# Two attention blocks in one Trainium2 launch: the division by the softmax sums of heads 0 to 5 goes from VectorE to ScalarE and GpSimd

## The chip, the cores and the metric

The kernel runs on the 8 cores of one Trainium2 chip, one image of the batch on each core, with no traffic between cores. The metric is the device time in microseconds of the slowest core. A core has TensorE (matmuls; its weight loads are shown apart as PEld), VectorE (DVE in the profile), ScalarE (ACT), GpSimd (POOL) and SyncE (SP), which issues most transfers. TensorE writes to PSUM, eight banks of 128 partitions by 512 fp32 numbers. The other engines work on SBUF, and VectorE and ScalarE on PSUM too.

## What is computed

Two layers of the same form: group norm, attention with 8 heads of width 64 over 1024 positions, an output projection and the residual.

```python
x_norm = _group_norm(x, norm_w, norm_b)
qkv = jnp.einsum('bchw,oc->bohw', x_norm, qkv_w) + qkv_b[None, :, None, None]
q, k, v = (qkv[:, 0], qkv[:, 1], qkv[:, 2])
attn = jnp.einsum('bhdi,bhdj->bhij', q * scale, k)
attn = jax.nn.softmax(attn, axis=-1)
out = jnp.einsum('bhij,bhdj->bhdi', attn, v)
out = jnp.einsum('bchw,oc->bohw', out, proj_w) + proj_b[None, :, None, None]
return x + out
```

The channels are C = 512 and an image is 32 by 32. The second layer lays out its projection weights in another order and is otherwise the same. The kernel leaves the softmax undivided until the values are summed: a head's output is divided by the sums of its exponentials (multiplied with their reciprocals) as the last step.

## The kernel before

A core keeps its image in SBUF as 4 tiles of 128 channels by 1024 positions. Each layer begins with the group norm and the projections of the first heads, then runs heads 0 to 7 one after the other, and ends with the output projection. Numbers called h_hi and h_lo, w_hi and w_lo and so on are the high and low parts of fp32 values for matmuls in a reduced format.

**A head** has 8 steps, one for each tile j of 128 keys. In a step TensorE makes two score banks of 128 keys by 512 queries (lines 1080 and 1085), ScalarE takes the exponentials of both (line 649) into one of five buffers `probs`, and TensorE multiplies them with the values (line 1095) into the output bank of the head, O0 for even heads, O1 for odd ones. The output of the first 512 queries stands in partitions 0 to 63 of the bank, that of the others in 64 to 127. Values lag: steps 1, 3, 5 and 7 do those of two and one steps before, so that tile 7 of head h is done in step 1 of head h + 1. The score banks are three, so a score bank is free again when the exponentials three before are done.

**Beside it**, TensorE fills three work banks in turn with what later heads need, at places listed in `EVEN_STEPS`, `ODD_STEPS` and `LAST_STEPS`: M is a bank of scores of the next head, whose maxima VectorE takes (line 714), Q and K are projections of the next pair of heads (in odd heads), R a row of maxima, D the denominators of the head before. A bank is filled again only when the engine that reads it is done with its last filling.

**The denominators.** The sum over the eight `probs` tiles is made by VectorE for tiles 0 and 1 (`sum_dve`, line 835) and by GpSimd for tiles 2 to 7 (`sum_pool`, line 530), one add for each tile. When tile 7 is added, TensorE sums over the partitions (D, line 1011), in step 2 of even heads before their scores and in step 1 of odd ones. ScalarE copies the result to `dens`, VectorE takes reciprocals (line 842), and SyncE spreads them over the partitions with 8 transfers for each head (line 431) into `recips`. Then VectorE multiplies the output bank with `recips` into `o_nat`, two instructions for the two halves (line 856), after step 5 of even heads and step 4 of odd ones. Heads 6 and 7 take other ways, without transfers. Of each pair of heads, ScalarE makes the high part (`o_high`, line 636) and VectorE the low part (`o_low`, line 863) of `o_nat`, for pair 0 in step 7 of head 2, for pair 1 in step 7 of head 4, for pair 2 in steps 0 and 3 of head 7.

**GpSimd** has, besides the adds, the low parts of the next weights (`w_low`, line 492), two instructions for each chunk, at the places `SPLIT_AT`: before tile 3 of heads 1, 3 and 5, and others.

The order of each engine is written out by hand in loops over heads and steps, and semaphores tie them. Each engine works strictly in its own order, so what stands behind a waiting instruction waits too.

Of the kernel before, what the change touches and what calls it, by code (L numbers as in the profile page):

```python
# [201 lines left out]
NORMALIZE_AT = (5, 4)  # L202
# [66 lines left out]
def build(nc, x, weights, params, y):  # L269
# [8 lines left out]
    with ctx:  # L278
# [18 lines left out]
        recips = sb("recips", [P, NH])  # L297
        o_nat = sb("o_nat", [P, T])
# [55 lines left out]
        o_normed = sem("o_normed")  # L354
        stats_parts = sem("stats_parts")
# [107 lines left out]
        def _(pool):  # L463
# [51 lines left out]

            def add(layer, h, tile):
                first = tile == TILES["pool"][h][0]
                if first:

                    pool.wait_ge(adds_dve, adds_upto("dve", layer, h, tile - 1))  # L520
                    if layer > 0 or h > 0:
                        before = (layer, h - 1) if h > 0 else (layer - 1, LAST - 1)
                        if before[1] >= SPREAD:
                            pool.wait_ge(filled_dve, upto("filled_dve", before[0], ("den", before[1], 0)))
                        else:
                            pool.wait_ge(filled_act, upto("filled_act", before[0], ("den", before[1], 0)))
                else:
                    pool.wait_ge(adds_pool, adds_upto("pool", layer, h, tile - 1))
                pool.wait_ge(exps_done, HALVES * steps(layer, h, tile))
                gp.tensor_tensor(sum_pool[:, :], (sum_dve if first else sum_pool)[:, :], probs_of(layer, h, tile)[:, :],  # L530
                                 ALU.add).then_inc(adds_pool, 1)

            for layer in range(LAYERS):
                start(layer)
                for h in range(HEADS):
                    for tile in range(JT):
                        chunk = layer * CHUNKS + SPLIT_AT.get((h, tile), LAYERS * CHUNKS)
                        if chunk < LAYERS * CHUNKS:
                            w_low(chunk)
                        if tile in TILES["pool"][h]:  # L540
# [3 lines left out]
        def _(act):  # L544
# [93 lines left out]

            def exp(layer, h, j, n):
# [22 lines left out]
            for layer in range(LAYERS):  # L662
                start(layer)
                turn = 0
                for h in range(HEADS):
                    for j in range(JT):
# [6 lines left out]
                        for item in early:  # L673
                            if for_act(item):
                                take(layer, item, place[item])
                        exp(layer, h, j, 0)
# [14 lines left out]
        def _(dve):  # L691
# [152 lines left out]
            def normalize(layer, h):  # L844
# [3 lines left out]
                elif h >= SPREAD:  # L848
                    dve.wait_ge(dve_drained, upto("dve", layer, ("den", h, 0)))
                else:  # L850
                    dve.wait_ge(recips_spread, 16 * SPREAD_DMAS * (layer * SPREAD + h + 1))
# [18 lines left out]
            for layer in range(LAYERS):  # L870
                start(layer)
                turn = 0
                for h in range(HEADS):
                    for j in range(JT):
# [31 lines left out]
                        elif h > 0 and j == NORMALIZE_AT[h % 2]:  # L906
                            normalize(layer, h - 1)
# [10 lines left out]
        def _(pe):  # L918
# [168 lines left out]
            def values(layer, h, j):  # L1087

                pe.wait_ge(exps_done, HALVES * steps(layer, h, j))
                if j == 0:  # L1090
                    claim(OUT_BANKS[h % 2], o_normed, HALVES * (layer * HEADS + h + 1))
# [124 lines left out]
```

## Time and profile before

| | us |
|---|---|
| median of 3 runs | 542.49 |
| the execution that was profiled, its time | 542.24 |
| its span, first to last instruction, slowest core (core 2) | 540.5 |
| spans of the other cores | 538.8 to 540.3 |
| TensorE busy | 522.1 |
| VectorE busy | 370.0 |
| ScalarE busy | 298.6 |
| GpSimd busy | 263.2 |

The granted clock of TensorE is 1.000 on every core but one (0.997). Between two runs of a kernel on all cores up to some per cent can lie: one of the three runs took 571.51 us, the others 542.46 and 542.49.

How to read it: a busy share says how much an engine had to do over the whole span, not whether anything waited for it. The timeline shows for single instructions when they began and how long they took. Where a row has a bracket, the engine was idle before it, with what ended that.

### The profile page before, as it was taken

What the parts mean: (1) busy time and instruction counts of PE and PEld (TensorE: products, weight loads), DVE (VectorE), ACT (ScalarE), POOL (GpSimd) and SP (SyncE); (2) the same over time, 40 slices, a digit from 0 to 9 for tenths busy, and PEclk for the clock granted to TensorE, in tenths of its full rate; (3) what the DMA queues carried; (4) which work ended last, traced back from release to release, by engine and by line L of the source; (5) the groups of instructions that cost most, each with busy time, mean ns of one, the idle gap of its engine ahead of it and who ended that gap; (6) DMA issues with size and microseconds to landing.
All of it is one profiled execution on the core that took longest, in us unless ns stands there. A gap on an engine that the chain in (4) does not pass through costs nothing.

```text
span 540.5 us, 6549 instructions; the slowest of 8 cores (538.8 to 540.5 us)
## 1 busy us (share of the span) xinstructions
PE 522.1 (97%) x2320; PEld 330.8 (61%) x2320; DVE 370.0 (68%) x567; ACT 298.6 (55%) x517; POOL 263.2 (49%) x148
## 2 busy tenths in 40 slices
PE   1999999999999999999999899999999999999997
PEld 1778656656655665544788675755575556555465
DVE  5757735876787677849772765387678767874873
ACT  2444658646955694573145836765586558646410
POOL 5830091858097719481062008366917790857000
PEclk9999999999999999999999999999999999999999
DMA  7120010100010200031010001020002000000004
GB/s 232 42 79 0 1 39 1 59 1 19 6 55 1 58 9 12 4 95 41 0 40 0 1 0 39 1 60 1 21 0 58 1 21 0 21 0 21 0 1 155
DMA packets 8960, 16.18 MB, mean 30 GB/s; under 512 B 2144, under 2 KB 5216, under 8 KB 8928
## 3 DMA queue, kind: packets, MB, share of 16 engines
q1 hardware_dynamic: 8640, 15.47, 9.6%
q8 instruction: 19, 0.31, 0.2%
q10 hardware_dynamic: 288, 0.29, 0.2%
q14 instruction: 13, 0.11, 0.1%
HBM read 10.51 MB, written 2.10 MB: 23 GB/s over the span
## 4 chain that ended last, share of the span: by engine, by line
PE 93%; DVE 2%; DMA 2%; ACT 1%; POOL 1%; issue 1%; SPq 0%; POOLq 0%
PE bank L933 31%; PE bank L1095 22%; PE bank L1080 13%; PE bank L993 12%; PE bank L1085 11%; PE bank L999 2%; DMA w_stage<-weights 2%; PE bank L1011 1%; DVE probs L768 1%; POOL h_lo L504 1%; DVE q_lm L706 0%; PE bank L1019 0%; PE bank L1005 0%; DVE h_lo L775 0%; POOL rstd L498 0%
## 5 line engine op out<-in xcount | busy, mean ns | idle before, releaser
L714 DVE TENSOR_REDUCE mx<-bank 128x1 f32<-128x512 f32 x256 | 163.7, 683 | 61.7 <-PE bank L993 58.1
L649 ACT ACTIVATE probs<-bank 128x512 f32<-128x512 f32 x256 | 143.5, 598 | 88.2 <-PE bank L1085 81.8
L530 POOL TENSOR_TENSOR sum_pool<-sum_pool,probs 128x1024 f32<-128x1024 f32 x68 | 162.7, 2392 | 7.2 <-ACT probs L649 2.5
L1095 PE MATMUL bank<-probs,v_sb 128*64 128x512 f32 x512 | 124.4, 605 | 0.0
L530 POOL TENSOR_TENSOR sum_pool<-sum_dve,probs 128x1024 f32<-128x1024 f32 x14 | 33.2, 2371 | 181.7 <-ACT probs L649 168.7
L1080 PE MATMUL bank<-q_hh,k_lh 128*128 128x512 f32 x256 | 107.2, 419 | 0.0
L1085 PE MATMUL bank<-q_lm,k_h 65*128 65x512 f32 x256 | 101.6, 397 | 0.0
L993 PE MATMUL bank<-k_lh,q_hh 128*128 128x512 f32 x256 | 82.4, 406 | 1.9 <-ACT q_hh L587 1.5
L1080 PEld LDWEIGHTS bank<-q_hh,k_lh 128*128 128x128 f32 x256 | 48.3, 189 | 40.7 <-issue 18.7
L933 PE MATMUL bank<-h_hi,w_hi 128*128 128x512 f32 x160 | 65.5, 410 | 1.1 <-DVE h_lo L775 0.6
L1095 PEld LDWEIGHTS bank<-probs,v_sb 128*64 128x64 f32 x512 | 30.9, 136 | 57.7 <-issue 30.3
L933 PE MATMUL bank<-h_hi,w_lo 128*128 128x512 f32 x160 | 64.2, 401 | 0.0
L933 PE MATMUL bank<-h_lo,w_hi 128*128 128x512 f32 x160 | 64.0, 400 | 0.0
L993 PEld LDWEIGHTS bank<-k_lh,q_hh 128*128 128x128 f32 x256 | 46.7, 190 | 25.0 <-DVE mx L714 11.5
L492 POOL TENSOR_TENSOR w_lo<-w_stage,w_hi 128x512 fp32r<-128x512 f32 x32 | 44.0, 1394 | 32.0 <-ACT w_hi L554 32.0
L1085 PEld LDWEIGHTS bank<-q_lm,k_h 65*128 65x128 f32 x256 | 48.5, 189 | 8.9 <-issue 0.6
L706 DVE SCALAR_TENSOR_TENSOR q_lm<-bank,par,q_hh 64x512 fp32r<-64x512 f32 x32 | 23.8, 748 | 31.3 <-ACT q_hh L579 30.8
L933 PEld LDWEIGHTS bank<-h_hi,w_hi 128*128 128x128 f32 x160 | 31.1, 194 | 8.5 <-DVE h_lo L775 1.5
L933 PEld LDWEIGHTS bank<-h_lo,w_hi 128*128 128x128 f32 x160 | 31.0, 194 | 7.0
L933 PEld LDWEIGHTS bank<-h_hi,w_lo 128*128 128x128 f32 x160 | 31.1, 195 | 6.3
L607 ACT ACTIVATE q_lm<-bank 1x512 fp32r<-1x512 f32 x32 | 18.7, 585 | 28.7 <-PE bank L999 28.4
L835 DVE TENSOR_TENSOR sum_dve<-probs 128x1024 f32<-128x1024 f32 x16 | 19.9, 1245 | 19.1 <-ACT probs L649 19.1
(72 smaller groups left out, 559.9 us busy)
## 6 DMA issues: line engine op xcount, KB each, us to landing
w_stage<-weights SPq DMA_DIRECT2D x16, 512.0 KB, 3.8
recips<-dens SPq DMA_DIRECT2D x96, 32.0 KB, 1.8
y<-x_res SPq DMA_DIRECT2D x8, 256.0 KB, 2.6
x_res<-x SPq DMA_DIRECT2D x3, 512.0 KB, 9.7
x_res<-x ACTq DMA_DIRECT2D x1, 256.0 KB, 5.2
x_res<-x SPq DMA_DIRECT2D x1, 256.0 KB, 5.0
par<-params ACTq DMA_DIRECT2D x1, 28.0 KB, 7.5
```

The lines of the kernel that those rows point to most:

```text
L492: gp.tensor_tensor(w_lo[:, slot, half_of(n)], w_stage[chunk % STAGES][:, half_of(n)], w_hi[:, slot, half_of(n)].bitcast(F32), ALU.subtract ...
L530: gp.tensor_tensor(sum_pool[:, :], (sum_dve if first else sum_pool)[:, :], probs_of(layer, h, tile)[:, :], ALU.add).then_inc(adds_pool, 1)
L607: sc.activation(q_lm[STACK[a]][D:D + 1, half_of(n)], ps[0:1, :], ACT.Copy, scale=-1.0).then_inc(act_drained, 1)
L649: sc.activation(probs_of(layer, h, j)[:, half_of(n)], bank[SCORE_BANKS[g % 3]][:, :], ACT.Exp, scale=SCALE).then_inc(exps_done, 1)
L706: v.scalar_tensor_tensor(out=out, in0=ps[rows, :], scalar=bias, in1=hi.bitcast(F32), op0=ALU.add, op1=ALU.subtract).then_inc(dve_drained, 1)
L714: v.reduce_max(mx[:, t, n:n + 1], ps[:, :], axis=AX.X).then_inc(dve_drained, 1)
L835: v.tensor_tensor(sum_dve[:, :], so_far[:, :], probs_of(layer, h, tile)[:, :], ALU.add).then_inc(adds_dve, 1)
L933: done = mm(out, a, b, start=(first and i == 0), stop=(last and i == 2))
L993: mm(out[:, :], q_hh[s][:, t * P:(t + 1) * P], k_lh[s][:, half_of(half)], start=True, stop=True).then_inc(filled_dve, 1)
L1080: mm(out, k_lh[s][:, keys], q_hh[s][:, half], start=True, stop=False)
L1085: mm(out, k_h1[s][:, keys], q_lm[s][:, half], start=False, stop=True).then_inc(scores_made, 1)
L1095: done = mm(o_ps[h % 2][rows_of(half), :], v_sb[:, j, h * D:(h + 1) * D], probs_of(layer, h, j)[:, half_of(half)], start=(j == 0), stop=(j ...
```

## The change

`normalize` of heads 0 to 5 leaves VectorE. In its place ScalarE copies the whole output bank of head h to a new SBUF buffer `o_raw` in step 2 of head h + 1, ahead of that step's exponentials, and GpSimd multiplies `o_raw` with `recips` into `o_nat`, again in two instructions, ahead of tile 6 of even heads and tile 5 of odd ones. The output bank is free when it is copied, not when it is multiplied. Heads 6 and 7 are as before.

```diff
-NORMALIZE_AT = (5, 4)
+POOL_NORMALIZE_AT = (6, 5)
+RAW_AT = 2
...
+            def normalize(layer, h):
+
+                pool.wait_ge(o_raw_made, layer * SPREAD + h + 1)
+                pool.wait_ge(recips_spread, 16 * SPREAD_DMAS * (layer * SPREAD + h + 1))
+                if h % 2 == 0 and layer * PAIRS + h // 2 > 0:
+                    pool.wait_ge(o_lo_made, HALVES * (layer * PAIRS + h // 2))
+                pool.wait_ge(adds_pool, adds_upto("pool", layer, h + 1, POOL_NORMALIZE_AT[(h + 1) % 2] - 1))
+                for half in range(HALVES):
+                    rows = rows_of(half)
+                    gp.tensor_tensor(o_nat[rows_of(h % 2), half_of(half)], o_raw[rows, :], recips[rows, :], ALU.mult).then_inc(o_normed, 1)
+                    pool.wait_ge(o_normed, HALVES * (layer * HEADS + h) + half + 1)
+
...
+                        if 0 < h <= SPREAD and tile == POOL_NORMALIZE_AT[h % 2]:
+                            normalize(layer, h - 1)
                         if tile in TILES["pool"][h]:
                             add(layer, h, tile)
...
+            def raw_out(layer, h):
+
+                act.wait_ge(values_used, steps(layer, h, JT - 1))
+                if layer * SPREAD + h > 0:
+                    act.wait_ge(o_normed, HALVES * (layer * HEADS + h))
+                sc.copy(o_raw[:, :], o_ps[h % 2][:, :]).then_inc(o_raw_made, 1)
+
...
+                        if 0 < h <= SPREAD and j == RAW_AT:
+                            raw_out(layer, h - 1)
                         exp(layer, h, j, 0)
...
-                elif h >= SPREAD:
+                else:
                     dve.wait_ge(dve_drained, upto("dve", layer, ("den", h, 0)))
-                else:
-                    dve.wait_ge(recips_spread, 16 * SPREAD_DMAS * (layer * SPREAD + h + 1))
...
-                        elif h > 0 and j == NORMALIZE_AT[h % 2]:
-                            normalize(layer, h - 1)
...
-                    claim(OUT_BANKS[h % 2], o_normed, HALVES * (layer * HEADS + h + 1))
+                    claim(OUT_BANKS[h % 2], *((o_raw_made, layer * SPREAD + h + 1) if h < SPREAD else (o_normed, HALVES * (layer * HEADS + h + 1))))
```

GpSimd's order in heads 1 and 2 of layer 0, from behind tile 2 of head 1, before (line 492 is `w_low`, line 530 an add):

```order
L492 TENSOR_TENSOR w_lo<-w_stage,w_hi 128x512 [waits w_hi_made] x2
L530 TENSOR_TENSOR sum_pool<-sum_pool,probs 128x1024 [waits exps_done,adds_pool] x5
L530 TENSOR_TENSOR sum_pool<-sum_dve,probs 128x1024 [waits exps_done,filled_for_act,adds_dve]
L530 TENSOR_TENSOR sum_pool<-sum_pool,probs 128x1024 [waits exps_done,adds_pool] x5
```

The same stretch of the change (line 545 is the add, line 528 the multiplication):

```order
L495 TENSOR_TENSOR w_lo<-w_stage,w_hi 128x512 [waits w_hi_made] x2
L545 TENSOR_TENSOR sum_pool<-sum_pool,probs 128x1024 [waits exps_done,adds_pool] x2
L528 TENSOR_TENSOR o_nat<-o_raw,recips 64x512 [waits adds_pool,recips_spread,o_raw_made]
L528 TENSOR_TENSOR o_nat<-o_raw,recips 64x512 [waits o_normed]
L545 TENSOR_TENSOR sum_pool<-sum_pool,probs 128x1024 [waits exps_done,adds_pool,o_normed]
L545 TENSOR_TENSOR sum_pool<-sum_pool,probs 128x1024 [waits exps_done,adds_pool] x2
L545 TENSOR_TENSOR sum_pool<-sum_dve,probs 128x1024 [waits exps_done,filled_for_act,adds_dve]
L545 TENSOR_TENSOR sum_pool<-sum_pool,probs 128x1024 [waits exps_done,adds_pool] x3
L528 TENSOR_TENSOR o_nat<-o_raw,recips 64x512 [waits adds_pool,recips_spread,o_raw_made]
L528 TENSOR_TENSOR o_nat<-o_raw,recips 64x512 [waits o_normed]
L545 TENSOR_TENSOR sum_pool<-sum_pool,probs 128x1024 [waits exps_done,adds_pool,o_normed]
L545 TENSOR_TENSOR sum_pool<-sum_pool,probs 128x1024 [waits exps_done,adds_pool]
```

Of head 1's five adds behind `w_low`, three now stand behind two multiplications, and of head 2's, two.

ScalarE's order in head 3, from the last projection of keys to tile 3 (in the change; line 606 is the copy of the keys, line 661 the new copy, line 673 an exponential). Before, the rows are the same without the one of line 661:

```order
L606 COPY k_lh<-k_h 64x512 [waits hi_made] x2
L661 COPY o_raw<-bank 128x512 [waits o_normed,values_used]
L673 ACTIVATE probs<-bank 128x512 [waits scores_made,adds_pool,values_used]
L673 ACTIVATE probs<-bank 128x512 [waits scores_made]
L571 CAST w_hi<-w_stage 128x512 [waits filled_for_act,w_loaded1]
L673 ACTIVATE probs<-bank 128x512 [waits scores_made,adds_pool,values_used]
```

The copy stands ahead of both exponentials of tile 2.

## Rows read from the trace of the kernel before

**Rows 1.** The page: busy time of TensorE, and the chain that ended last.
```profile
PE 522.1 (97%) x2320; PEld 330.8 (61%) x2320; DVE 370.0 (68%) x567; ACT 298.6 (55%) x517; POOL 263.2 (49%) x148
...
PE 93%; DVE 2%; DMA 2%; ACT 1%; POOL 1%; issue 1%; SPq 0%; POOLq 0%
```
**Rows 2.** Busy time by stretch: head 1 of layer 0, then head 2; columns named first.
```profile
core 2: us, PE busy (x) PEld busy (x) DVE busy (x) ACT busy (x) POOL busy (x), PEclk, DMA share, GB/s
81.00:110.70 29.70, 29.70 (x137) 18.45 (x136) 20.67 (x31) 19.86 (x35) 16.47 (x8) 1.00 0.09 27
110.70:131.00 20.30, 20.30 (x97) 11.11 (x96) 14.38 (x23) 11.10 (x21) 14.57 (x8) 1.00 0.05 14
```
**Rows 3.** Timeline, GpSimd, heads 1 and 2: start, us, instruction, count, idle before.
```profile
96.38 2.38 POOL L530 TENSOR_TENSOR sum_pool<-sum_dve,probs 128x1024 f32<-128x1024 f32 x1 [12.99 <-ACT probs L649]
98.71 2.53 POOL L492 TENSOR_TENSOR w_lo<-w_stage,w_hi 128x512 fp32r<-128x512 f32 x2
101.19 12.24 POOL L530 TENSOR_TENSOR sum_pool<-sum_pool,probs 128x1024 f32<-128x1024 f32 x5
...
121.12 12.25 POOL L530 TENSOR_TENSOR sum_pool<-sum_pool,probs 128x1024 f32<-128x1024 f32 x5
```
**Rows 4.** Timeline, weight loads for the denominators of heads 1 and 2.
```profile
115.64 0.16 PEld L1011 LDWEIGHTS bank<-sum_pool,ones 128*32 128x32 f32 x8 [0.81 <-issue]
...
137.93 0.16 PEld L1011 LDWEIGHTS bank<-sum_pool,ones 128*32 128x32 f32 x8 [0.36 <-issue]
```
**Rows 5.** Groups by line and shape: busy us, mean ns of one.
```profile
L492 POOL TENSOR_TENSOR w_lo<-w_stage,w_hi 128x512 fp32r<-128x512 f32 x32 | 44.0, 1394 | 32.0 <-ACT w_hi L554 32.0
L484 POOL MEMSET k_h<- 1x1024 f32 x3 | 2.8, 944 | 0.2
L466 POOL MEMSET ident<- 128x128 f32 x1 | 0.2, 204 | 0.3 <-POOLq L1210 0.3
L605 ACT COPY v_sb<-bank 128x512 f32<-128x512 f32 x16 | 9.4, 585 | 18.2 <-PE bank L933 18.1
L856 DVE TENSOR_TENSOR o_nat<-bank,recips 64x512 f32<-64x512 f32 x32 | 22.0, 688 | 12.2 <-DMA recips<-dens 11.5
```
**Rows 6.** Timeline, ScalarE, head 1: exponentials of tile 2, then `w_high`.
```profile
95.13 1.09 ACT L649 ACTIVATE probs<-bank 128x512 f32<-128x512 f32 x2
96.10 0.62 ACT L554 CAST w_hi<-w_stage 128x512 fp32r<-128x512 f32 x1
```
**Rows 7.** Timeline, weight load for the second score bank of tile 3, head 1.
```profile
96.02 0.19 PEld L1080 LDWEIGHTS bank<-q_hh,k_lh 128*128 128x128 f32 x1
```
**Rows 8.** Timeline, VectorE, head 2, steps 1 and 2.
```profile
114.25 1.22 DVE L835 TENSOR_TENSOR sum_dve<-probs 128x1024 f32<-128x1024 f32 x1
115.38 0.68 DVE L714 TENSOR_REDUCE mx<-bank 128x1 f32<-128x512 f32 x1
```
**Rows 9.** Timeline, TensorE, head 2, step 2: the two M banks.
```profile
116.78 0.63 PE L993 MATMUL bank<-k_lh,q_hh 128*128 128x512 f32 x2
```
**Rows 10.** Timeline, VectorE, head 2: `normalize` of head 1, `o_low` of pair 0.
```profile
129.92 1.41 DVE L856 TENSOR_TENSOR o_nat<-bank,recips 64x512 f32<-64x512 f32 x2 [1.94 <-DMA recips<-dens]
131.46 3.11 DVE L863 SCALAR_TENSOR_TENSOR o_lo<-o_nat,par,o_hi 128x512 fp32r<-128x512 f32 x2
```
**Rows 11.** Timeline, head 4: GpSimd's last two adds, VectorE's `o_low` of pair 1.
```profile
181.57 5.18 POOL L530 TENSOR_TENSOR sum_pool<-sum_pool,probs 128x1024 f32<-128x1024 f32 x2
...
183.74 0.75 DVE L863 SCALAR_TENSOR_TENSOR o_lo<-o_nat,par,o_hi 128x512 fp32r<-128x512 f32 x1 [0.17 <-ACT o_hi L636]
185.26 2.04 DVE L863 SCALAR_TENSOR_TENSOR o_lo<-o_nat,par,o_hi 128x512 fp32r<-128x512 f32 x1 [0.77 <-ACT o_hi L636]
```
**Rows 12.** Timeline, layer 0, head 7: GpSimd's `w_low`, VectorE's `o_low` and sums, TensorE's last denominators.
```profile
242.00 3.57 POOL L492 TENSOR_TENSOR w_lo<-w_stage,w_hi 128x512 fp32r<-128x512 f32 x2 [1.79 <-ACT w_hi L554]
...
239.67 1.62 DVE L835 TENSOR_TENSOR sum_dve<-probs 128x1024 f32<-128x1024 f32 x1 [3.81 <-ACT probs L649]
...
242.66 3.46 DVE L863 SCALAR_TENSOR_TENSOR h_lo<-o_nat,par,h_hi 128x512 fp32r<-128x512 f32 x2
...
254.64 2.49 DVE L835 TENSOR_TENSOR sum_dve<-sum_dve,probs 128x1024 f32<-128x1024 f32 x2
...
258.28 0.20 PEld L1019 LDWEIGHTS bank<-sum_dve,ones 128*64 128x64 f32 x4 [0.35 <-issue]
```
**Rows 13.** Timeline, TensorE, head 1: two M banks in step 6; then the waits of its loads.
```profile
106.19 0.75 PE L993 MATMUL bank<-k_lh,q_hh 128*128 128x512 f32 x2
...
PEld bank L993 <- DVE mx L714: 11.5, 18, 0.8
```

More of the change, by code:

```diff
@@ L297, in build @@
         recips = sb("recips", [P, NH])
+        o_raw = sb("o_raw", [P, NH])
         o_nat = sb("o_nat", [P, T])
@@ L354, in build @@
         o_normed = sem("o_normed")
+        o_raw_made = sem("o_raw_made")
         stats_parts = sem("stats_parts")
```

## The prediction

> **What bounds the kernel now.** I read the page first: TensorE is busy for 522.1 of 540.5 us, and the chain that ended last runs through it for 93% [rows 1]. Then the busy time by stretch: in head 1 it is busy for 29.70 of 29.70 us and in head 2 for 20.30 of 20.30, at the full granted clock, while VectorE has 20.67 and 14.38 us of work, ScalarE 19.86 and 11.10, GpSimd 16.47 and 14.57 [rows 2]. So nobody holds TensorE up in the heads that the change touches, and VectorE has room. What VectorE is relieved of can be worth only what TensorE now loses to it. That is little: its weight loads wait 11.5 us for maxima, in 18 waits [rows 13], but loads run ahead of matmuls, and the matmuls stay back to back. The one trace I find is that two M banks in step 6 of head 1 take 0.75 us where other pairs take 0.63 [rows 9, 13], some 0.1 us, once in each of heads 1, 3 and 5 of both layers: 0.6 us in all.
>
> The question is then which cover the added work uses up. The timeline of GpSimd answers it. In head 1 it starts at 96.38 when ScalarE has tile 2, and then has no gap: add, two `w_low`, five adds 2.45 us apart, done at 101.19 + 12.24 = 113.43 [rows 3]. TensorE asks for this sum (the weight load of the denominators) at 115.64, so the slack is 2.21 us [rows 3, 4]. In head 2, with no `w_low`, the adds end at 133.37 and the load comes at 137.93: slack 4.56 us. Heads 3 and 5 are as head 1, head 4 is as head 2, and layer 1 as layer 0.
>
> **The pieces and their cost.** Removed from VectorE: 24 of the 32 multiplications of 0.688 us, 16.5 us [rows 5]. It is worth the 0.6 us above.
>
> Added to ScalarE: 12 copies of a PSUM bank. The nearest row is the copy of a bank to `v_sb`, 0.585 us; neighbours overlap a little, as two exponentials take 1.09 us together, so a copy moves what is behind it by 0.50 us [rows 5, 6]. In even heads ScalarE idles around it. In odd heads the exponentials of tile 2 start right behind earlier work at 95.13 and would start at 95.63. Two things follow. The first exponential ends at 96.23 instead of 95.73, and the weight load that needs its bank, at 96.02 now [rows 7], comes at about 96.28: TensorE loses 0.26 us. And GpSimd's first add comes 0.50 us later.
>
> Added to GpSimd: 24 multiplications with 512 columns on 64 partitions. No row has that shape. Columns decide and partitions do not, if one goes by the two fills: 944 ns for 1x1024, 204 ns for 128x128 [rows 5]. So I take `w_low`, 512 columns, two SBUF inputs: 2.53 us for two where nothing disturbs it, 1.27 each [rows 3]; 1.39, the mean with the disturbed ones, is the upper bound [rows 5], half of 1.27 the lower one. Each also waits for its own semaphore and for that of the first half; adds that do so are 0.08 us apart [rows 3], and the add behind them waits for one thing more. I take 2.8 us for both with their gaps.
>
> *Odd heads (six places).* The adds end at 113.43 + 0.50 + 2.8 = 116.73 in head 1, TensorE's load comes at about 116.8 instead of 115.64: 1.15 us late, the 0.26 included. A second thing is then late. VectorE adds tiles 0 and 1 of head 2 at 114.25, 0.8 us behind GpSimd's last add [rows 8]. Moved by 0.26 that is 114.5, and GpSimd's last add now runs from 116.73 - 2.38 = 114.35. Both have two SBUF inputs, and rows show that such instructions take turns: in head 4 `o_low`, 0.75 us alone, takes 2.04 when it meets an add of GpSimd [rows 11]. So VectorE's add ends at about 117.8, the maximum behind it at 118.4 instead of 116.06 [rows 8], and TensorE's second M bank, which needs that bank, starts at 118.6 instead of 117.0 [rows 9]. Behind it is 1.6 us lost in each odd head, 9.6 us in all.
>
> *Even heads 2 and 4 (four places).* The multiplication stands ahead of tile 6 and waits for the transfers, which land at 129.9 (VectorE's multiplication starts then, after 1.94 us of waiting for them) [rows 10]. Tile 5 is added by 128.5 [rows 3], so GpSimd now idles 1.4 us. Then 2.8 us and two adds, 2.45 + 2.38 = 4.83 [rows 3], end at 137.55, against a load at 137.93 [rows 4]. That would just do. But these are the heads in which VectorE makes `o_low` of the finished pair. Now its two instructions (3.11 us, blocked behind the last add [rows 10]) come between GpSimd's: the first when the multiplications are done, the second when tile 6 is. What a turn costs GpSimd is seen twice: the two last adds of head 4 take 5.18 us instead of 4.83 with one turn of `o_low` [rows 11], and two `w_low` in head 7 take 3.57 instead of 2.53 with two turns [rows 3, 12]. That is 0.34 to 0.52 us a turn; I take 0.45. The sum is ready at 138.45, and TensorE loses 0.6 us, 2.4 in four places. If `o_low` fell elsewhere, nothing is lost.
>
> The Trainium skill (SBUF — State Buffer, section "SBUF: two separate sides") says that the two engines share one pair of SBUF ports as an exclusive lock, and that whoever comes second is blocked for the whole instruction; the same page adds about 115 ns behind VectorE's end. By it a turn of `o_low` would cost GpSimd 0.87 us instead of 0.45, and the four places 3.4 us more. The trace agrees with the turns, not with that price.
>
> *Head 6 and the tail.* In head 6 the multiplications stand ahead of tiles 6 and 7, whose sum is asked for late, so TensorE does not wait. But GpSimd then works 2.8 us longer into head 7, where VectorE sums alone. Its first sum already takes 1.62 instead of 1.22 by meeting GpSimd [rows 12]. In layer 0 the two sums, `o_low` and GpSimd's two `w_low` now follow in turns, and I count `o_low` ending 2.3 us later. Behind it VectorE has no gap up to its last sum, which ends at 254.64 + 2.49 = 257.13, and TensorE asks for it at 258.28 [rows 12]. The slack of 1.15 is used up: 1.2 us lost. Layer 1 has no `w_low` there and a gap in VectorE's work; I count nothing.
>
> The first part of `o_high` waits for GpSimd's slower halves, some 0.6 us in heads 2 and 4, in front of exponentials that TensorE needs only after 5 us of projections: nothing. The output bank is asked for two heads later: nothing.
>
> **The sum**: 9.6 + 2.4 + 1.2 - 0.6 = 12.6 us. The profiled execution took 542.24 us, 1.7 above its span and 0.25 below the median of the runs, 542.49. That gives 554.8 us, 2.3% above the median.
>
> **Rivals.**
>
> *VectorE's add comes first in the odd heads.* In head 1 I have GpSimd's last add at 114.35 and VectorE's at 114.5, 0.15 us apart, less than my error in 2.8. From there on VectorE goes first and GpSimd's last add waits for its 1.22 us: the sum is ready at about 118.0, 2.4 us late, but the maximum is in time. Six times 2.4 + 3.0 for the rest: 17.4 us, 559.6. For it: every gap that I have left out makes GpSimd later. Chance 0.25.
>
> *A turn costs GpSimd the whole instruction of VectorE.* Then each is 0.75 + 0.08 instead of 0.45, and the even heads lose 1.4 us each instead of 0.6: 3.0 us more, 557.8. Against it: the 0.34 and 0.52 us read above. (This is how the page on SBUF has it.) Chance 0.05.
>
> *The mechanism is right but leaner.* The VectorE add does not hold the M bank up, and even heads and the tail keep their cover (0.4 and 1.15 us are near the edge): 6 x 1.15 - 0.6 = 6.3, 548.5. Chance 0.17.
>
> *The cover holds: not slower.* If 64 partitions cost GpSimd half of 128, both multiplications take 1.5 us with their gaps, the sum of head 1 is ready at 115.43, and only ScalarE's 0.26 us in each odd head remains: 6 x 0.26 - 0.6 = 1.0, 543.2. It decides at about 1.7 us for both. For it: no row has the shape. Against it: the fills. Chance 0.10.
>
> *Relief of VectorE pays.* If TensorE lost to VectorE what its loads wait for maxima, up to 11.5 us would come back, 531. Against it: 20.30 of 20.30 us busy. Chance 0.03.
>
> The rest, 0.40, is my forecast; alone it lies between 551 and 557.5, with the 2.8 us uncertain by 0.3.
>
> **From the cases to the numbers.** 2% is 10.8 us, about what a measurement of this kernel can tell from no change, and lies at 553.3, below my value but inside its own range. Slower takes 0.28 of my 0.40 and all of the first two rivals: 0.58. Faster is 0.03, and 0.39 remain for within 2%. The range is 545.5 to 561: it leaves out the covered and the faster case and a little above the first rival.
>
> **What would show it.** GpSimd's new line: mean of 1.27 us for 64x512, two for each head. ScalarE: the copy near 0.585 us. TensorE: in heads 2, 4 and 6 the load of the denominators waits for GpSimd, about 1 us each; in heads 3 and 5 about 0.6. VectorE's add of tiles 0 and 1 in even heads: some 3.3 us instead of 1.22 if GpSimd is first (my forecast), 1.22 with a longer last add of GpSimd if not. Its wait for transfers (11.5 us in all now [rows 5]) moves to GpSimd, in even heads only. The granted clock should stay at 1.000. Wrong would be: no wait of TensorE for `sum_pool`, with the multiplications near 0.65 us; or waits at places that I count as covered, above all in head 7 or at `o_high`, which would make it slower than my range.

## The result, and the profile after

The changed kernel takes **556.51 us** (median of 4 runs, 556.10 to 557.32) against 542.48 us for the kernel before in the same runs. The ratio is **1.0257, with a 95% interval of 1.024 to 1.0273**: slower, by 14.0 us. The forecast was 554.8 us. A few runs fell in a slower state of the chip, as one of the kernel before (571.51 us) and one of `e5_add_later` below (617.34 us, four cores at a clock of 0.82 to 0.86); they are in no ratio, and not in the time given for `e5_add_later`.

The page, of the slowest core (7), beside [rows 1]; then the groups of GpSimd's new multiplications and of VectorE's first sums:

```profile
span 554.6 us, 6584 instructions; the slowest of 8 cores (550.0 to 554.6 us)
...
PE 526.3 (95%) x2320; PEld 331.4 (60%) x2320; DVE 368.8 (66%) x543; ACT 305.2 (55%) x529; POOL 298.6 (54%) x172
...
PE 60%; POOL 19%; DVE 8%; issue 3%; ACT 3%; SPq 3%; DMA 3%; POOLq 0%; ACTq 0%; DVEq 0%
...
L861 DVE TENSOR_TENSOR sum_dve<-probs 128x1024 f32<-128x1024 f32 x16 | 30.8, 1925 | 26.1 <-ACT probs L673 26.1
...
L528 POOL TENSOR_TENSOR o_nat<-o_raw,recips 64x512 f32<-64x512 f32 x24 | 30.7, 1277 | 8.3 <-DMA recips<-dens 6.2
```

GpSimd worked 35 us longer (298.6 against 263.2), and 30.7 of these are its 24 multiplications of 1.277 us. VectorE lost 24 instructions and is busy just as long (368.8 against 370.0): most of the time that it no longer multiplies, it stands blocked, and its 16 sums of a first pair now take 1.93 us in the mean, where they took 1.25. The chain that ended last ran through TensorE for 93% [rows 1]. Now it does for 60%, and GpSimd holds 19% of it.

The eight cores differ more than before (then 538.8 to 540.5 us, clock 0.997 to 1.000). The view of the cores after:

```profile
core 1: 550.0 us, clock 0.999
core 2: 550.4 us, clock 1.000
...
core 5: 554.0 us, clock 0.997
core 6: 552.6 us, clock 1.000
core 7: 554.6 us, clock 0.997
```

A span also holds the part ahead of head 0, and against the same core before that part was between 1.6 us shorter (core 2) and 2.0 us longer (core 6) in this execution. So there are two questions: what costs every core some 12 us, and what costs cores 5 and 7 another 2 to 3. For the first I read core 2, the core of the rows of before. Its timeline, by engine: first the sum of head 1 (GpSimd, VectorE, weight loads), then the sum of head 2, then the end of layer 0.

```profile
105.04 2.63 POOL L528 TENSOR_TENSOR o_nat<-o_raw,recips 64x512 f32<-64x512 f32 x2 [0.17 <-POOL sum_pool L545]
107.75 7.26 POOL L545 TENSOR_TENSOR sum_pool<-sum_pool,probs 128x1024 f32<-128x1024 f32 x3
...
112.70 3.39 DVE L861 TENSOR_TENSOR sum_dve<-probs 128x1024 f32<-128x1024 f32 x1
...
115.13 0.19 PEld L1033 LDWEIGHTS bank<-sum_pool,ones 128*32 128x32 f32 x8 [1.86 <-issue]
...
116.75 0.19 PEld L1015 LDWEIGHTS bank<-k_lh,q_hh 128*128 128x128 f32 x1 [0.49 <-DVE mx L740]
...
129.86 2.64 POOL L528 TENSOR_TENSOR o_nat<-o_raw,recips 64x512 f32<-64x512 f32 x2 [1.57 <-DMA recips<-dens]
132.57 5.53 POOL L545 TENSOR_TENSOR sum_pool<-sum_pool,probs 128x1024 f32<-128x1024 f32 x2
...
131.92 1.12 DVE L887 SCALAR_TENSOR_TENSOR o_lo<-o_nat,par,o_hi 128x512 fp32r<-128x512 f32 x1 [4.09 <-ACT o_hi L653]
133.28 2.56 DVE L887 SCALAR_TENSOR_TENSOR o_lo<-o_nat,par,o_hi 128x512 fp32r<-128x512 f32 x1 [0.24 <-ACT o_hi L653]
...
138.22 0.19 PEld L1033 LDWEIGHTS bank<-sum_pool,ones 128*32 128x32 f32 x8 [0.80 <-issue]
...
254.23 3.35 DVE L928 RECIPROCAL recips<-bank 128x512 f32<-128x512 f32 x1
...
257.63 0.19 PEld L955 LDWEIGHTS bank<-o_hi,w_hi 128*128 128x128 f32 x1 [1.89 <-DVE recips L928]
...
263.18 0.20 PEld L1041 LDWEIGHTS bank<-sum_dve,ones 128*64 128x64 f32 x4 [0.35 <-issue]
```

*Head 1.* GpSimd's adds end at 107.75 + 7.26 = 115.01, and the load of the denominators follows at 115.13. It stood idle for 1.86 us, where before it did so for 0.81 [rows 4]. VectorE's add came in at 112.70 while GpSimd's last add ran, took 3.39 us instead of 1.22 [rows 8], and the weight load of the second M bank then waited 0.49 us for the maximum behind it. *Head 2.* GpSimd waits 1.57 us for the transfers, VectorE makes `o_low` between its instructions, and the two last adds take 5.53 us instead of the 4.83 of an undisturbed pair. The load stands idle 0.80 instead of 0.36 us [rows 4]. *End of layer 0.* The output projection waits 1.89 us for the reciprocals of head 6, and the last denominators (L1041) come without a longer wait than before [rows 12].

The waits of core 2's weight loads add these up; columns are us in total, times, longest:

```profile
PEld bank L1033 <- issue: 15.0, 12, 1.9
PEld bank L1015 <- DVE mx L740: 14.4, 24, 0.8
...
PEld bank L955 <- DVE recips L928: 1.9, 1, 1.9
```

For the same core before, the loads of the denominators waited 7.0 us in 12 waits, those of M 11.5 in 18 [rows 13], and the one for the reciprocals 0.8. The denominators wait 8.0 us more, and six M banks that did not wait do so now.

What TensorE itself lost I read step by step: the start of each step's first score matmul after, less the same start before, on the same core. Where this difference grows, TensorE has lost time. On core 2:

| place | lost | times | sum |
|---|---|---|---|
| sum of heads 1, 3, 5 (head 2, 4, 6, step 2) | 1.07 | 6 | 6.4 |
| second M bank behind it | 0.33 | 6 | 2.0 |
| sum of heads 2, 4 (head 3, 5, step 2) | 0.38 to 0.43 | 4 | 1.6 |
| heads 1, 3, 5, step 4 | 0.08 to 0.09 | 6 | 0.5 |
| layer 0: head 7 step 2, and end | 0.27 + 0.97 | 1 | 1.2 |
| all | | | 11.7 |

(Its span grew by 9.9 only, because the part ahead of head 0 was 1.6 us shorter in this execution.)

**What sets the slowest core.** The same place of core 7 (VectorE, GpSimd, weight load, then TensorE), and its busy time by stretch around it, in the columns of [rows 2]:

```profile
113.81 1.22 DVE L861 TENSOR_TENSOR sum_dve<-probs 128x1024 f32<-128x1024 f32 x1
...
108.87 8.36 POOL L545 TENSOR_TENSOR sum_pool<-sum_pool,probs 128x1024 f32<-128x1024 f32 x3
...
113.81 3.42 POOL L545 TENSOR_TENSOR sum_pool<-sum_pool,probs 128x1024 f32<-128x1024 f32 x1
...
117.34 0.19 PEld L1033 LDWEIGHTS bank<-sum_pool,ones 128*32 128x32 f32 x8 [2.96 <-issue]
...
117.38 0.78 PE L1033 MATMUL bank<-sum_pool,ones 128*32 128x256 f32 x8 [2.10 <-POOL sum_pool L545]
```

```profile
100.00:112.00 12.00, 12.00 (x57) 7.12 (x56) 8.59 (x16) 6.46 (x12) 11.52 (x7) 1.00 0.14 44
112.00:118.00 6.00, 3.90 (x22) 1.46 (x21) 3.52 (x5) 1.35 (x3) 5.15 (x2) 0.98 0.00 0
117.80:121.00 3.20, 3.20 (x11) 2.33 (x8) 1.23 (x2) 1.46 (x3) 0.00 (x0) 0.50 0.00 0
118.00:125.00 7.00, 7.00 (x27) 4.29 (x24) 3.60 (x6) 3.14 (x6) 3.10 (x2) 0.77 0.01 2
125.00:131.00 6.00, 6.00 (x30) 3.52 (x28) 4.53 (x7) 2.81 (x5) 5.80 (x3) 1.00 0.10 27
```

Here VectorE's add got through first: it took its 1.22 us, and GpSimd's last add, the third of the three, took 3.42 us, so that the three took 8.36 instead of 7.26 us. The sum was 2.3 us late instead of 1.07, and TensorE paused for 2.10 us. Then the granted clock was 0.77 in the mean of 7 us, because from 117.8 to 121.0 it stood at 0.50, the lower of its two levels (1.2 instead of 2.4 GHz). In all, head 2 cost this core 3.7 us where it cost core 2 1.4. The same order came at head 4 of core 7 (2.18 instead of 1.40, clock not lower afterwards) and at one head of core 5, with a lower clock behind it. That is 3 of 48 places, and they are on the two cores with the longest spans. The longest of the six others is core 6 with 552.6 us, so that these places cost this execution 2.0 us. In the three other timed executions the longest core again stood at 554.2 to 555.2 us with a mean clock of 0.997. That fits, but does not show the same there: core 3 of the kernel before has a mean of 0.997 too, from a stretch at 0.50 ahead of head 0, and in that kernel VectorE's add begins 0.8 us after GpSimd's last one has ended.

The two orders are decided by very little: in 45 of the 48 places GpSimd's last add begins 0.03 to 0.05 us ahead of VectorE's, in the three others the two begin within 0.01 us of each other.

### The profile page after: what moved, and what is told of

Its sections match the earlier page's. It is cut to its first block, busy times and chain, and to the rows that moved or that the text cites. A ratio compares the mean times of both kernels' runs of the same rounds, so it can differ in the third digit from the quotient of the medians.

```text
span 554.6 us, 6584 instructions; the slowest of 8 cores (550.0 to 554.6 us)
## 1 busy us (share of the span) xinstructions
PE 526.3 (95%) x2320; PEld 331.4 (60%) x2320; DVE 368.8 (66%) x543; ACT 305.2 (55%) x529; POOL 298.6 (54%) x172
## 4 chain that ended last, share of the span: by engine, by line
PE 60%; POOL 19%; DVE 8%; issue 3%; ACT 3%; SPq 3%; DMA 3%; POOLq 0%; ACTq 0%; DVEq 0%
PE bank L955 26%; POOL sum_pool L545 13%; PE bank L1117 11%; PE bank L1102 7%; PE bank L1015 7%; PE bank L1107 6%; POOL o_nat L528 4%; SPq L434 3%; DVE sum_dve L861 2%; POOL w_lo L495 2%; DMA recips<-dens 1%; DVE mx L740 1%; DMA par<-params 1%; PE bank L1033 1%; ACT k_h L596 1%
## 5 line engine op out<-in xcount | busy, mean ns | idle before, releaser
L545 POOL TENSOR_TENSOR sum_pool<-sum_pool,probs 128x1024 f32<-128x1024 f32 x68 | 167.5, 2463 | 7.0 <-ACT probs L673 2.5
L1102 PE MATMUL bank<-q_hh,k_lh 128*128 128x512 f32 x256 | 108.5, 424 | 0.1
L1015 PE MATMUL bank<-k_lh,q_hh 128*128 128x512 f32 x256 | 83.9, 409 | 2.1 <-ACT q_hh L604 1.5
L861 DVE TENSOR_TENSOR sum_dve<-probs 128x1024 f32<-128x1024 f32 x16 | 30.8, 1925 | 26.1 <-ACT probs L673 26.1
L528 POOL TENSOR_TENSOR o_nat<-o_raw,recips 64x512 f32<-64x512 f32 x24 | 30.7, 1277 | 8.3 <-DMA recips<-dens 6.2
```

What stands on the lines that cost most here:

```text
L528: gp.tensor_tensor(o_nat[rows_of(h % 2), half_of(half)], o_raw[rows, :], recips[rows, :], ALU.mult).then_inc(o_normed, 1)
L861: v.tensor_tensor(sum_dve[:, :], so_far[:, :], probs_of(layer, h, tile)[:, :], ALU.add).then_inc(adds_dve, 1)
L1015: mm(out[:, :], q_hh[s][:, t * P:(t + 1) * P], k_lh[s][:, half_of(half)], start=True, stop=True).then_inc(filled_dve, 1)
L1102: mm(out, k_lh[s][:, keys], q_hh[s][:, half], start=True, stop=False)
```

## The experiments

Three theories stood behind them. **A**, the forecast's: TensorE loses only where a sum stands behind GpSimd's new work, and how much is set by the slack, by the turns of VectorE and by the race between GpSimd's last add and VectorE's add. **B**: ScalarE's copies in front of exponentials are the cost. **C**: the added work costs by itself, by contention, wherever it is put. Distances are of core 2 throughout, against the same core before; times are medians, with the ratio to the kernel before and its 95% interval.

| run | us | ratio | interval |
|---|---|---|---|
| after | 556.51 | 1.0257 | 1.024 to 1.0273 |
| e1_copy_only | 543.58 | 1.0018 | 1.0009 to 1.0028 |
| e2_pool_only | 546.90 | 1.0076 | 1.006 to 1.0092 |
| e3_raw4 | 551.68 | 1.0166 | 1.015 to 1.0182 |
| e4_late | 552.15 | 1.0174 | 1.0156 to 1.0192 |
| e5_add_later | 552.39 | 1.0178 | 1.0161 to 1.0195 |
| e6_add_earlier | 563.18 | 1.0364 | 1.0345 to 1.0383 |
| e7_half_columns | 545.49 | 1.0048 | 1.0033 to 1.0063 |
| e8_o_low_later | 553.51 | 1.0195 | 1.0179 to 1.021 |
| e9_odd_behind | 546.47 | 1.0060 | 1.0043 to 1.0077 |
| e10_odd_behind_o_low | 544.42 | 1.0026 | 1.0015 to 1.0038 |

### The copy alone

The kernel before, with ScalarE's copy beside VectorE's multiplications.

```diff
+                sc.copy(o_raw[:, :], o_ps[h % 2][:, :]).then_inc(o_raw_made, 1)
...
+                        if 0 < h <= SPREAD and j == RAW_AT:
+                            raw_out(layer, h - 1)
                         exp(layer, h, j, 0)
```

> The kernel before, with ScalarE's 12 copies of the output banks added in step 2 of heads 1 to 6, and nobody reading them; VectorE still multiplies from PSUM. Theory A (GpSimd's multiplications make the denominators late): the copies alone cost what the change showed in step 4 of odd heads, about 0.1 us six times, perhaps 0.26; GpSimd's adds of odd heads end 0.5 us later and still 1.7 us ahead of TensorE: 543 to 544.5 us. Theory B (ScalarE's copies in front of the exponentials are the cost): 550 us or more.

Measured: 543.58 us, so B falls. TensorE loses 0.09 to 0.10 us in step 4 of heads 1, 3 and 5, and 0.28 in head 7 of layer 0. The weight load that was forecast to be late is late: in the timeline of the weight loads it waits for the exponential,

```profile
96.15 0.19 PEld L1092 LDWEIGHTS bank<-q_hh,k_lh 128*128 128x128 f32 x1 [0.26 <-ACT probs L659]
```

but it runs ahead of its matmul, and of the 0.26 us only 0.09 reach TensorE. The 0.27 us at head 7 belong to the copies, since the next run, without a copy, does not have them. How a copy in earlier heads does it I did not find.

### GpSimd's work alone

The kernel before, with two more multiplications of 64x512 on GpSimd that nobody reads.

```diff
+                    gp.tensor_tensor(o_extra[rows_of(h % 2), :], recips[rows, :], recips[rows, :], ALU.mult).then_inc(extra_made, 1)
```

> The kernel before, with two multiplications of GpSimd (recips with itself into a buffer that nobody reads) at the places where the change has its own, and with the same wait for the transfers; no copies, and VectorE still does the real work. Theory A: without the copy GpSimd's adds end 0.5 us earlier than in the change, so TensorE waits about 0.6 us for each sum of heads 1, 3 and 5 and about 0.3 for the M bank behind it, 0.4 us for each sum of heads 2 and 4, and 1 us at the end of layer 0: 549.5 to 552 us. GpSimd's last add of odd heads then begins 0.5 us ahead of VectorE's add on every core. Theory B: 542.5 to 544 us.

Measured: 546.90 us, between the two theories: more than B gave, 2.6 us less than the least that A gave. The reason is in the group of the multiplications and in the timeline:

```profile
L525 POOL TENSOR_TENSOR o_extra<-recips 64x512 f32<-64x512 f32 x24 | 24.9, 1037 | 8.5 <-DMA recips<-dens 6.6
```

```profile
113.69 2.51 DVE L850 TENSOR_TENSOR sum_dve<-probs 128x1024 f32<-128x1024 f32 x1
...
115.23 0.19 PEld L1027 LDWEIGHTS bank<-sum_pool,ones 128*32 128x32 f32 x8 [0.97 <-issue]
```

With one tensor as both operands a multiplication takes 1.037 us instead of 1.277. Without the copy and with these 0.48 us less, the sum of an odd head is 0.17 to 0.21 us late in five of six places (0.50 in the sixth). The M bank is late by 0.33 all the same, since VectorE's add is still blocked behind GpSimd's last one. Even heads lose nothing; the end of layer 0 loses 0.88. As a test of the full cost of GpSimd's share this run is too light, and I do not use it as one.

### The copy two steps later

```diff
-RAW_AT = 2
+RAW_AT = 4
```

> The change with one number altered: the copy stands in step 4 of the next head instead of step 2. Theory A: GpSimd's first add of odd heads is no longer 0.5 us late, the sums of odd heads are awaited 0.5 us less (0.55 instead of 1.07), six times; and GpSimd's last add begins well ahead of VectorE's on all cores, so that the three places where VectorE came first (cores 5 and 7) are gone: 551 to 553.5 us. Theory B (the copy costs in front of any exponentials): 556 us, as the change.

Measured: 551.68 us. The sums of odd heads are late by 0.71 instead of 1.07 us, the M banks by 0.33 as before, even heads by 0.37 to 0.49. So 0.36 of the 1.07 us come from the copy in front of the exponentials of tile 2, the rest from GpSimd's own time. VectorE came first nowhere. The run is 4.8 us faster than the changed kernel; on core 2 TensorE loses 2.5 us less, and the rest fits the slowest core's places where VectorE was first.

### All multiplications behind the last tile

The multiplications of heads 0 to 4 stand behind tile 7, and `o_high` and `o_low` move with them.

```diff
-O_HIGH_AT = {(2, JT - 1): 0, (4, JT - 1): 1,
+O_HIGH_AT = {(3, 4): 0, (5, 4): 1,
...
-O_LOW_AT = {(2, JT - 1): 0, (4, JT - 1): 1,
+O_LOW_AT = {(3, 6): 0, (5, 6): 1,
...
+                        if 0 < h < SPREAD and tile == JT - 1:
+                            normalize(layer, h - 1)
```

> The change with GpSimd's multiplications of heads 0 to 4 behind the add of tile 7 instead of in front of tile 5 or 6 (head 5 stays in front of tile 6 of head 6), and the high and low parts of pairs 0 and 1 made in steps 4 and 6 of heads 3 and 5. Same work on every engine. Theory A: no sum is late but through ScalarE, whose copy of the denominators of heads 1 and 3 now waits for the multiplication, about 0.5 us; with 1 us at the end of layer 0: 544 to 548 us. Theory C (contention of VectorE and GpSimd over SBUF costs the time wherever the multiplications stand): 553 us or more.

Measured: 552.15 us, a miss. Both late sums and late M banks of step 2 are gone. But `o_low` now stands ahead of six maxima in head 3, and TensorE waits for those. The timelines of VectorE and of the weight loads:

```profile
157.47 2.87 DVE L889 SCALAR_TENSOR_TENSOR o_lo<-o_nat,par,o_hi 128x512 fp32r<-128x512 f32 x1
160.26 3.73 DVE L742 TENSOR_REDUCE mx<-bank 128x1 f32<-128x512 f32 x6
...
160.99 0.19 PEld L1017 LDWEIGHTS bank<-k_lh,q_hh 128*128 128x128 f32 x1 [1.80 <-DVE mx L742]
```

That is 1.52 us in step 7 of heads 3 and 5, and 0.82 more in step 4 of head 2. The run shows that the waits of step 2 can be moved away, not that the work is free, and so it did not decide against C.

### VectorE's add one step later, and one earlier

VectorE's add in even heads one step later (then GpSimd is clearly first), or one place earlier (then VectorE is).

```diff
-ADD_AT = ((1, 3), (1, 0))
+ADD_AT = ((2, 0), (1, 0))
```

> The change with VectorE's add of tiles 0 and 1 of even heads moved behind one maximum, from the fourth maximum of step 1 to the start of step 2. Theory A: it then comes in the middle of GpSimd's last add, is blocked as before, but the maximum that frees the M bank is already taken, so the 0.33 us behind each late sum of heads 1, 3 and 5 are gone (2 us in all), the wait for the sum stays at 1.07, and the close race is over on every core, so cores 5 and 7 do no worse than the others: 552 to 554.5 us. If the race does not matter for the slowest core, only 2 us go: 554.5.

```diff
-ADD_AT = ((1, 3), (1, 0))
+ADD_AT = ((1, 2), (1, 0))
```

> The change with the same add moved one maximum forward, so that it is ready some hundredths of a us ahead of GpSimd's last add of heads 1, 3 and 5. Theory A: VectorE comes first everywhere, GpSimd's last add takes about 3.4 us instead of 2.35, TensorE waits 2.2 instead of 1.07 us for each of six sums and the 0.33 us behind it are gone: 5 us more, and more still where the granted clock falls behind the wait as it did on core 7 (about 1.3 us each): 560 to 568 us. Rival: the order of the two makes no difference for the sum of both waits: 556 us.

Measured: 552.39 and 563.18 us, both inside what A gave; but the second run is not the test that it was meant to be. The later add, in VectorE's timeline and in the waits of the loads:

```profile
114.34 2.79 DVE L861 TENSOR_TENSOR sum_dve<-probs 128x1024 f32<-128x1024 f32 x1
```

```profile
PEld bank L1033 <- issue: 15.1, 12, 1.9
PEld bank L1015 <- DVE mx L740: 11.4, 18, 0.8
```

The M banks are back at 18 waits and 11.4 us, the late sums stay at 1.06 to 1.09. No core has a sum that waits for VectorE's add: the spans are 547.8 to 550.1 us in the profiled execution. Of the 4.1 us between this run and the changed kernel 2.0 are the six M banks. The rest fits what the slowest core of the changed kernel paid where VectorE was first.

The earlier add (VectorE, GpSimd, weight load):

```profile
113.40 1.23 DVE L861 TENSOR_TENSOR sum_dve<-probs 128x1024 f32<-128x1024 f32 x1 [0.68 <-POOL sum_pool L545]
...
108.49 8.34 POOL L545 TENSOR_TENSOR sum_pool<-sum_pool,probs 128x1024 f32<-128x1024 f32 x3
...
116.94 0.19 PEld L1033 LDWEIGHTS bank<-sum_pool,ones 128*32 128x32 f32 x8 [2.93 <-issue]
```

GpSimd's three adds take 8.34 us, the length seen on core 7 after the change, and in five of six places of core 2 the sum is late by 2.14 us. But VectorE was first in 19 of the 48 places only, and on cores 1, 3 and 7 in none. There the add, one maximum earlier, holds up one maximum more, and the M banks behind the late sum cost TensorE 0.92 us instead of 0.33. VectorE's add of core 1 at this place:

```profile
113.08 3.42 DVE L861 TENSOR_TENSOR sum_dve<-probs 128x1024 f32<-128x1024 f32 x1 [0.68 <-POOL sum_pool L545]
```

The earlier add also costs 0.44 to 0.54 us in step 3 of head 0 of each layer, where there is no race. On core 1 TensorE loses 4.7 us more than after the change (16.0 against 11.3) without a single place where VectorE was first. So the run prices one such place, at 2.14 us of lateness, and does not show that the 6.7 us come from the order. That the time fell inside what was expected is in part luck. The spans are 554.7 to 561.3 us, five of the eight cores have a mean clock below 1.000, and the slowest has 0.991.

### Half the columns

GpSimd multiplies 256 of the 512 columns, so half of the output of heads 0 to 5 is left out.

```diff
+                    cols = slice(half * NH, half * NH + NH // 2)
+                    gp.tensor_tensor(o_nat[rows_of(h % 2), cols], o_raw[rows, 0:NH // 2], recips[rows, 0:NH // 2], ALU.mult).then_inc(o_normed, 1)
```

> The change with half of GpSimd's work in the multiplications: each does 256 of its 512 columns, and the other columns of o_nat keep a zero written once at the start. So half of each head's output is left out for heads 0 to 5, and the time is that of the smaller work only. Theory A: GpSimd ends 1.28 us earlier, more than the 1.07 us that TensorE waits in odd heads and the 0.4 in even ones, so both waits go altogether, with the 0.33 behind; 0.09 us six times and part of the 1.25 at the end of layer 0 stay: 543 to 545.5 us. If something besides the length of GpSimd's chain made the waits (a semaphore, the copies), 550 us or more.

Measured: 545.49 us. The group of the multiplications, then the waits of the weight loads, denominators first:

```profile
L531 POOL TENSOR_TENSOR o_nat<-o_raw,recips 64x256 f32<-64x256 f32 x24 | 17.5, 729 | 9.0 <-DMA recips<-dens 6.9 <-POOL sum_pool L548 1.2
```

```profile
PEld bank L1036 <- issue: 7.0, 12, 0.8
...
PEld bank L1018 <- DVE mx L743: 14.2, 24, 0.8
```

All sums are in time, at the 7.0 us of before. The six M banks still are not (24 waits, 14.2 us; TensorE loses 0.30 each), as VectorE's add still meets GpSimd's last one. The two losses of an odd head are thus separate: one needs the slack to be used up, the other only that the two adds meet.

### `o_low` later

```diff
-O_LOW_AT = {(2, JT - 1): 0, (4, JT - 1): 1,
+O_LOW_AT = {(3, 1): 0, (5, 1): 1,
```

> The change with VectorE's low parts of pairs 0 and 1 in step 1 of heads 3 and 5 instead of step 7 of heads 2 and 4. Theory A: they no longer come between GpSimd's last two adds of even heads, which then take 2.38 us each instead of 2.73, so the 0.4 us in each of the four places go, and nothing else: 1.6 us less, 554.9 us. If the wait for the transfers alone makes those sums late, the 0.4 stay: 556.5 us.

Measured: 553.51 us. GpSimd's timeline and the waits:

```profile
132.70 4.88 POOL L545 TENSOR_TENSOR sum_pool<-sum_pool,probs 128x1024 f32<-128x1024 f32 x2
```

```profile
PEld bank L1033 <- issue: 13.2, 12, 1.9
```

The two last adds of head 2 take 4.88 instead of 5.53 us, and no even head is late: without a turn of `o_low` the slack just does, as forecast. The odd heads are unchanged. The time fell by 3.0 us where 1.6 were expected. On core 2 TensorE loses 1.5 us less; the rest fits the slowest core, since VectorE was first in one place only (head 4 of layer 1, core 5). Again that is the longest core, 551.8 us, with a stretch of lower clock behind.

### The same work in better places

The odd heads' multiplications stand behind tile 7 and the copy in step 4. That ScalarE's copy of the denominators need not wait for them, SyncE's transfers wait instead. The second version adds the later `o_low`.

```diff
-                    if layer * HEADS + a > 0:
-                        act.wait_ge(o_normed, HALVES * (layer * HEADS + a))
+                    if layer * SPREAD + a > 0:
+                        act.wait_ge(recips_spread, 16 * SPREAD_DMAS * (layer * SPREAD + a))
...
+                    if layer * HEADS + h > 0:
+                        sp.wait_ge(o_normed, HALVES * (layer * HEADS + h))
...
+                        if h % 2 and h < SPREAD and tile == JT - 1:
+                            normalize(layer, h - 1)
```

> The change with the multiplications of odd heads (for heads 0, 2, 4) behind the add of tile 7, those of even heads where the change has them, the copy in step 4, and the wait that keeps recips from being overwritten moved from ScalarE's copy of the denominators to the transfers on SyncE, so that ScalarE doesn't wait for GpSimd there. The same work on every engine as in the change. Theory A: no sum of an odd head is late (they end 0.5 us earlier and without 2.7 us ahead of them), the four even ones cost 0.4 us each, the end of layer 0 1.3: 545 to 546 us. Theory C (the two engines' turns over SBUF cost wherever the multiplications stand): 551 us or more.

> The kernel of e9_odd_behind with VectorE's low parts of pairs 0 and 1 in step 1 of heads 3 and 5 as well. Theory A: all waits for sums are gone and only the 1.3 us at the end of layer 0 are left: 543.5 to 544.5 us, that is, not faster than the kernel before, whose TensorE had no time to give back but 0.1 us six times. Theory C: 551 us or more.

Measured: 546.47 us, 0.5 above what was expected, and 544.42 us. The waits of the second one:

```profile
PEld bank L1037 <- issue: 7.0, 12, 0.8
PEld bank L1019 <- DVE mx L744: 11.5, 18, 0.8
```

Denominators and M banks stand where they stood before the change, with all 24 multiplications done by GpSimd (1.494 us in the mean here, so they are even slower) and all 12 copies by ScalarE. What is left is 0.27 us in head 7 and 1.10 at the end of layer 0. Theory C falls: the work costs 1.4 us where it stands now (0.26%), and 12.6 of the 14.0 us were its placement, with that of `o_low`. It also does not pay: TensorE was busy all through these heads [rows 2], and no version is faster than the kernel before.

## Why the prediction came out as it did

The time lies 1.7 us above the forecast, inside the range. Step by step, on core 2:

- **GpSimd's 2.8 us.** The multiplications measured 1.277 us against 1.27, both with their gaps 2.71 (105.04 to 107.75). That columns decide and partitions do not was an estimate; 256 columns on the same 64 partitions took 0.729.
- **Odd heads, 1.6 us in each of six.** 1.40 measured, plus 0.09 in step 4: 8.9 us against 9.6. The order, GpSimd first and VectorE's add blocked for 3.39 us, was as forecast in 45 of 48 places. One term was mis-sized: ScalarE's copy does delay exponentials by some 0.45 us and the weight load by 0.26, but TensorE loses 0.09, since its loads run ahead. I had carried the load's lateness over to the engine whole. The same holds for the M bank: its load waits 0.49 us and TensorE loses 0.33.
- **Even heads, 0.6 us in each of four.** 0.40 measured, from turns of `o_low`; e8 takes the turns away and the loss with them. GpSimd's two adds lengthened by 0.70 us with two turns, 0.35 each, where I had taken 0.45. The Trainium skill (SBUF — State Buffer, section "SBUF: two separate sides") has whoever comes second blocked for the whole instruction. The trace agrees, both ways: VectorE's add took 3.39 us behind GpSimd's, and GpSimd's add on core 7 took 3.42 instead of 2.40 behind VectorE's. What the forecast had wrong is to price a turn as a fixed sum, or as all of VectorE's instruction. The blocked add pays what is left of VectorE's instruction when it starts. Single adds, in head 4 of the kernel before and in head 2 after the change:

```profile
184.02 2.74 POOL L530 TENSOR_TENSOR sum_pool<-sum_pool,probs 128x1024 f32<-128x1024 f32 x1
...
132.57 2.72 POOL L545 TENSOR_TENSOR sum_pool<-sum_pool,probs 128x1024 f32<-128x1024 f32 x1
```

In the first, `o_low` ends at 183.74 + 0.75 = 184.49 [rows 11], 0.47 us behind the add's start, and the add takes 0.34 us more than an undisturbed one of 2.40. In the second, `o_low` ends at 131.92 + 1.12 = 133.04, 0.47 us behind the start: 0.32 us more. On core 7 VectorE ends 1.22 us behind the start: 1.02 us more. Each time it is the rest of VectorE's instruction less 0.13 to 0.20 us.

- **The end of layer 0, 1.2 us.** 0.97 + 0.27 measured, but not where I had it. The 0.27 us stand in step 2 of head 7 and come with the copies alone (e1). As for the 0.97, I charged the last sum with its 1.15 us of slack. TensorE was held up earlier, by the reciprocals of head 6, which stand in the same queue of VectorE behind the late sums and `o_low`: 1.89 us of waiting instead of 0.81. The last sum was then in time. The forecast looked at one reader of the delayed queue, not at the first. That the sizes agree is luck.
- **VectorE relieved, a gain of 0.6 us.** None appeared. The load of the M pair in step 6 of head 1 waits 0.29 us before and after, so what holds it was not VectorE's multiplications, and the term had no ground.
- **What was missed.** The four terms come to 12.6 by the forecast and 11.7 by measurement, and the changed kernel is 14.0 us slower. Most of the rest is the rival "VectorE's add comes first", which I had as a case for all places together. It happened in 3 of 48, with a margin of 0.04 us elsewhere where I had 0.15, and the time is that of the slowest core: a few lost races on one core are enough. Core 7 paid 3.1 us for two of them (2.3 in head 2, 0.8 in head 4). Of the 2.3, some 1.2 are the longer pause (2.32 instead of 1.07), and the rest fell in the stretch with the lower clock, which I had expected to stay at 1.000. Core 7 had been 0.6 us shorter than core 2 before, so its 3.1 us do not count in full. e3 and e5 take the race away, and both are some 2 us faster than the losses of core 2 alone make them; e5's profiled execution has no core above 550.1 us.

Open is why the clock fell after one pause of core 7 and not after the other of nearly the same length (e6 has it too: at 0.50 behind five of its 19 places with the long wait, and behind two of the 29 with the short one), and why a copy on ScalarE costs 0.27 us in head 7.

## What to carry to other kernels

Before work goes to an idler engine, look where a saturated TensorE asks for that engine's results: with a slack of 2.21 us, 2.7 us of new work and 0.5 us of a copy ahead of the sum cost most of 14 us, and the same work placed better 1.4. For a queue that gets late, price the first consumer that reads anything from it, and count lateness of a weight load as a bound of what TensorE loses, not as the loss. Where two engines would start on SBUF within some hundredths of a us of each other, price both orders, and expect the dearer one on the slowest of eight cores. Price a collision by what is left of the other engine's instruction, not by a fixed sum.

## What the runs showed of the hardware

- A GpSimd multiplication of 64x512 takes 1.277 us with two tensors and 1.037 us with one tensor as both operands (24 each).
- An add of VectorE that begins 0.03 us behind one of GpSimd takes 3.39 us. One that is first takes 1.22, and GpSimd's add then takes 3.42 instead of 2.40.
- An add of GpSimd that starts while VectorE's instruction still has 0.47 us to go takes 0.32 to 0.34 us longer than an undisturbed one of 2.40, with 1.22 us to go 1.02 us.
- TensorE's granted clock stood at 0.50, its lower level, for 3.2 us behind a pause of 2.10 us, on a core that had 1.00 in the 12 us from 100 to 112. Behind a pause of nearly the same length in head 4 of the same core it did not fall.
